# A gated-linear-attention layer with eight experts: GpSimd's weight remainders moved by a step, ScalarE's first rounded output put ahead of its second value copy, and new orders in the second and the last pair

## The chip, the cores and the metric

The kernel runs on one core of one Trainium2 chip. The metric is the device time of one execution in microseconds (us). Three timed runs of the kernel before gave a median of 269.22 us (269.09 to 269.51). The profile was taken from one further execution, of 269.49 us.

## The reference

Input are 16 sequences of 128 token numbers. All arithmetic is float32.

```
h  = base_weight.T[x] + lora_A[x] @ lora_B                # 16 x 128 x 256
y  = layernorm(h)
q, k, v = y@Wq, y@Wk, y@Wv                                # 4 heads; dk 64, dv 128
gk = log_sigmoid(y @ gk_w1 @ gk_w2 + gk_b2) / 16
b  = cumsum of gk inside each chunk of 64 tokens
chunk:  o = (q*exp(b)/8) @ H + (causal (q*exp(b)/8) @ (k*exp(-b)).T) @ v
        H = exp(b_last).T * H + (k*exp(b_last-b)).T @ v
o  = o / rms(o) * g_norm_w * silu(y@Wg)
h  = h + o @ Wo
# 8 experts; expert e takes 16 tokens of each sequence
h  = h + (silu(z@w1[e]) * (z@w3[e])) @ w2[e],  z = layernorm(h)    # F = 704
```

## The kernel before, in words

Every float32 matrix product is made of three products of rounded numbers: each operand is split into a rounded high part and a remainder (`x_hi`, `x_lo`), and `split_mm` (L1139 to L1146) sums high by high, high by low and low by high in a PSUM bank. A high part is a copy by ScalarE (L542); a remainder is a subtraction by VectorE, or, for the experts' first weights, by GpSimd (L456, L460, L531).

**Pairs and steps.** The sixteen sequences are worked on in eight pairs (0 to 7; t is the sequence inside a pair). There are eight steps, i = 0 to 7, and each of the five engines has its own `step(i)`, an order written by hand. In step i the engines work on up to four pairs: `en` = i+1 (embedding and first layernorm), `fw` = i (projections, decay), `bk` = i-1 (scores times values, gating, transposition of the gated output), `cc` = i-2 (output projection, second layernorm). Engines wait for one another by semaphores alone. ScalarE and VectorE run the steps 3 to 6 as one hardware loop; TensorE and GpSimd have all steps written out.

**Around a step's end.** TensorE ends a step with the second v projection (`v_proj(fw, 1)`), the transposition of the gated output of the first sequence (`o_transpose(bk, 0)`, L1237), the second output gate (`output_gate(fw, 1)`) and `o_transpose(bk, 1)`. The next step opens with the transposition of the normed x (L1296), whose bank 3 is the bank from which the gated output of the first sequence was read: it waits for `o_low(bk, 0)` (L866), VectorE's remainder. Ahead of that remainder VectorE makes the first norm of the next pair (`first_normed(en)`, L833, two TENSOR_SCALAR from SBUF to SBUF) and the scaled q and k (`gated_qk(fw)`, L932 and L935). `o_low(bk, 0)` needs ScalarE's `o_high(bk, 0)`, and this the transposition.

**The v bank.** Both v projections of a pair use bank 5 (the last pair's second one bank 7), so `v_proj(fw, 1)` waits for ScalarE's `v_copy(fw, 0)` (L1231). The scores of a pair write bank 5 too and wait for `v_copy(fw, 1)`.

**GpSimd.** Its step: two gathers of embeddings for pair i+2 (L444, indirect DMAs, only up to i = 5), `second_rstd(cc)`, `head_scales(bk, 0)` and `(bk, 1)` (L485, L488), `first_rstd(en)` (L493, L496), and in the steps 2 to 7 `split_first(cc)`: the remainders of chunk c = i-2 of the first expert's weights (L456 and L460), after ScalarE's `split_high(i)` made the high parts.

**The closing.** Behind the loop each engine has a written-out order for the last pair L = 7 and the pair before, M = 6. In the last step (`late(fw)`) ScalarE and TensorE have orders of their own. At the end the second layernorm of pair 6 (`second_residual(M)` L914, `second_norm(M)` L820 and L828) and that of pair 7 lead to the inputs of the experts, and TensorE begins the first expert when `x2lo_done` says that the last remainder is there (L1415).

**The experts.** Eight experts follow; TensorE runs products, and ScalarE, VectorE and GpSimd split the weights of the next expert beside them.

Of the kernel before, what the change touches and what calls it, by code (L numbers as in the profile page):

```python
# [29 lines left out]
FC = -(-F // P)  # L30
# [36 lines left out]
def layer_kernel(nc, ids, table, w_attn, w_o, low_rank, g_norm, w13, w2,  # L67
# [5 lines left out]
    with ctx:  # L73
# [160 lines left out]
        def on(j):  # L234

            return not isinstance(j, int) or 0 <= j < NP
# [52 lines left out]
        def first_chunk(i):  # L289
            return not isinstance(i, int) or 0 <= i - 2 < FC  # L290
# [128 lines left out]
        def _(pool):  # L419
# [19 lines left out]
            def gather(j):  # L439
                if j > 1:  # L440
                    for t in range(2):
                        pool.wait_ge(gathered[t], 16 * (j - 1))
                for t in range(2):
                    nc.gpsimd.indirect_dma_start(  # L444
                        Hres[:, 2 * j + t, :], None, table,
                        bass.IndirectOffsetOnAxis(ap=ids_ok[:, 2 * j + t:2 * j + t + 1], axis=0)).then_inc(
                            of(j, open_gathered[t], gathered[t]), 16)
# [50 lines left out]
            def step(i):  # L498
                en, bk, cc = i + 1, i - 1, i - 2
                if i == 0:  # L500

                    pool.wait_ge(wa_v_in, 16)
                    pool.wait_ge(wa_g_in, 16)
                if i + 2 < NP:
                    gather(i + 2)
                if on(cc):
                    second_rstd(cc)
                if on(bk):
                    head_scales(bk, 0)
                    head_scales(bk, 1)  # L510
                if on(en):
                    first_rstd(en)
                if first_chunk(i):
                    split_first(cc)

            for i in range(NP):
                step(i)

            for t in range(2):
                head_scales(NP - 1, t)  # L520
            wait_apart(pool, mv2_done, NP - 1, pool_passed)
# [18 lines left out]
        def _(act):  # L540
# [104 lines left out]
            def step(i):  # L645
                en, fw, bk, cc = i + 1, i, i - 1, i - 2
                second = isinstance(i, int) and i == 1
                if not opened(fw) and not second:
                    x_high(fw)
                    table_set(TABLE_LN_EXP)  # L650
                parts = rank_parts(i)
                act.wait_ge(lrx_done, i + 2)
                need(act, lora_done, least(i + 1, NP))
                need(act, z_done, i)
                if parts.start == 0:
                    last = copy(lr_x[0:RANK, 0, :], lr_ps[0:RANK, 0, :])
                if parts.stop == 2:
                    last = copy(lr_x[0:RW, 1, :], lr_ps[:, 1, :])
                last.then_inc(lrx_hi_done, 1)
                act.wait_ge(lrx_hi_done, i + 2)  # L660
                copy(lr_x[3 * BLK:3 * BLK + RANK, parts, :], lr_x[0:RANK, parts, :].bitcast(f32)).then_inc(lrx_dup_done, 1)
                if second:
                    table_set(TABLE_LN_EXP)
                if opened(fw):
                    act.wait_ge(wa_v_in, 16)
                    copy(wa_hi[:, :, WQKG - RANK:], wa_raw[:, :, WQKG:]).then_inc(wa_hi_done, 1)
                    act.wait_ge(wa_g_in, 16)
                    copy(wa_hi[:, :, WQK - RANK:WQKG - RANK], wa_raw[:, :, WQK:WQKG]).then_inc(wa_hi_done, 1)
                log_sigmoid(fw)
                if opened(fw):  # L670
                    v_copy(fw, 0)
                    decays(fw)
                    v_copy(fw, 1)
                    x_high(en)
                    table_set(TABLE_SILU)
                    silu(fw, 0)
                    silu(fw, 1)
                    return
                square(bk, 0)
                if on(cc):  # L680
                    second_normed(cc)
                if late(fw):
                    decays(fw)
                    table_set(TABLE_SILU)
                    square(bk, 1)
                    v_copy(fw, 0)
                    x2_high(cc)
                    v_copy(fw, 1)
                    split_high(i)
                    return  # L690
                square(bk, 1)
                if first_chunk(i):
                    split_high(i)
                decays(fw)
                v_copy(fw, 0)
                table_set(TABLE_SILU)
                silu(fw, 0)
                if on(cc):
                    x2_high(cc)
                v_copy(fw, 1)  # L700
                o_high(bk, 0)
                silu(fw, 1)
                o_high(bk, 1)

            steps(act, step)


            L, M = NP - 1, NP - 2
            square(L, 0)
            o_high(M, 0)  # L710
            square(L, 1)
            silu(L, 0)
            silu(L, 1)
            o_high(M, 1)
            table_set(TABLE_LN_EXP)
            o_high(L, 0)
            o_high(L, 1)
# [62 lines left out]
        def _(dve):  # L780
# [211 lines left out]
            def step(i):  # L992
                en, fw, bk, cc = i + 1, i, i - 1, i - 2
                if not opened(fw):
                    dve.wait_ge(xhi_done, fw + 1)
                    nc.vector.tensor_tensor(x_lo[:, :, :].rearrange("p k n -> p (k n)"), xt_ps[:, :],
                                            x_hi[:, :, :].rearrange("p k n -> p (k n)").bitcast(f32),
                                            ALU.subtract).then_inc(xlo_done, 1)
                if on(i - 3):
                    x2_low(i - 3)  # L1000
                if on(bk):
                    mask_scores(bk)
                parts = rank_parts(i)
                dve.wait_ge(lrx_hi_done, i + 2)
                nc.vector.tensor_tensor(lr_x[2 * BLK:2 * BLK + RANK, parts, :], lr_ps[0:RANK, parts, :],
                                        lr_x[0:RANK, parts, :].bitcast(f32), ALU.subtract).then_inc(lrx_lo_done, 1)
                if opened(fw):
                    wa_low(2, slice(WQKG, WCOLS))
                    wa_low(3, slice(WQK, WQKG))
                    first_residual(en)  # L1010
                    first_stats(en)
                    log_sigmoid(fw)
                    first_aggr(en)
                    running_sums(fw)
                    first_normed(en)
                    gated_qk(fw)
                    return
                if on(cc):
                    second_residual(cc)
                    second_norm(cc)  # L1020
                if isinstance(i, int) and i == 1:
                    split_wo()
                log_sigmoid(fw)
                if late(fw):
                    running_sums(fw)
                    sums(bk, 0)
                    gated_qk(fw)
                    sums(bk, 1)
                    return
                first_residual(en)  # L1030
                sums(bk, 0)
                running_sums(fw)
                first_stats(en)
                sums(bk, 1)
                gated(bk, 0)
                first_aggr(en)
                gated(bk, 1)
                first_normed(en)
                gated_qk(fw)
                o_low(bk, 0)  # L1040
                o_low(bk, 1)

            steps(dve, step)
# [1 line left out]


            L, M = NP - 1, NP - 2
            x2_low(M - 1)
            mask_scores(L)
            gated(M, 0)  # L1050
            gated(M, 1)
            sums(L, 0)
            o_low(M, 0)
# [2 lines left out]
            o_low(M, 1)  # L1056
            gated(L, 1)
            o_low(L, 0)
            second_residual(M)
            o_low(L, 1)  # L1060
            second_norm(M)

            def close_h2(t):
# [72 lines left out]
        def _(pe):  # L1136
# [151 lines left out]
            def step(i):  # L1288
# [81 lines left out]
                    q_and_k(fw)  # L1370
                v_proj(fw, 0)
                if late(fw):
                    xt2(cc)
                    v_proj(fw, 1)
                    return
                output_gate(fw, 0)
                if on(cc):
                    xt2(cc)
                v_proj(fw, 1)
                if on(bk):  # L1380
                    o_transpose(bk, 0)
                output_gate(fw, 1)
                if on(bk):
                    o_transpose(bk, 1)

# [4 lines left out]

            L, M = NP - 1, NP - 2
            scores(L)
            output_gate(L, 0)
            values(L, 0)
            values(L, 1)
            o_transpose(M, 0)
            output_gate(L, 1)
            o_transpose(M, 1)
            output_projection(M, 0).then_inc(closing["half_wo"], 1)
            o_transpose(L, 0)  # L1400
            output_projection(M, 1).then_inc(wo_done, 1)
            o_transpose(L, 1)
            for t in range(2):
                output_projection(L, t, close_wo[t]).then_inc(closing["wo"], 1)
            keep_warm(7)
# [119 lines left out]
```

## Time and profile before

| | before |
|---|---|
| median of three runs | 269.22 us (269.09 to 269.51) |
| profiled execution | 269.49 us, of which the span from the first to the last instruction is 267.8 us |
| TensorE matmul busy | 247.0 us (92%) |
| VectorE, ScalarE, GpSimd busy | 196.9 us (74%), 186.7 us (70%), 123.8 us (46%) |
| start of the steps 1 to 7 (first transposition of x) | 26.27, 44.58, 63.32, 82.08, 100.84, 119.60, 138.36 us |
| start of the first expert | 170.86 us |
| mean granted clock of TensorE | 0.994 |

The profile is one execution. Engine names in it: PE is TensorE, PEld its weight loads, DVE is VectorE, ACT is ScalarE, POOL is GpSimd, SP issues most DMAs. A start is in us from the span's start. ScalarE and VectorE let an instruction begin a little before the one ahead has ended, so durations in a row sum to slightly more than the time that passes.

### The profile page before, as it was taken

Reading aid. Unit: us, or ns where it says so; the run is one execution under the profiler, and the core shown is the slowest. Engines: PE = TensorE matmul, PEld = TensorE weight load, DVE = VectorE, ACT = ScalarE, POOL = GpSimd, SP = SyncE. Lnnn points to the kernel's source line nnn. Section 1 sums busy time; section 2 is a strip of 40 time slices with the busy share of each in tenths; the row PEclk is TensorE's granted clock in tenths of the full one; section 3 lists DMA queues with packets and bytes.
Section 4 is the critical chain, followed back from the end, with each engine's and each line's share of the span. In section 5 each row is a group of like instructions: output and inputs, shape, how many; then the busy total and the mean of one; then the engine's idle time right before and its main releaser. Section 6 shows DMA issues by size and latency. Waiting matters only on the chain. (4 is left out here: it accounts for less than half of the span.)

```text
span 267.8 us, 5910 instructions
## 1 busy us (share of the span) xinstructions
PE 247.0 (92%) x1912; PEld 228.8 (85%) x1912; DVE 196.9 (74%) x446; ACT 186.7 (70%) x388; POOL 123.8 (46%) x150
## 2 busy tenths in 40 slices
PE   5599979998998989989989899999999999999995
PEld 5487858986987968969969699899999999999994
DVE  5648887797897897987987698456766757676653
ACT  4365966595695695776875854887877778777741
POOL 3415244174282481550731451077765767676500
PEclk9999997999999999999999999999999999999999
DMA  3687273002102102100101001495759495650211
GB/s 121 93 298 301 45 292 87 23 18 43 39 4 42 42 0 42 42 0 0 42 0 29 13 1 42 151 358 162 227 187 324 155 331 180 251 198 0 82 39 39
DMA packets 11673, 29.06 MB, mean 109 GB/s; under 512 B 1408, under 2 KB 6272, under 8 KB 11648
## 3 DMA queue, kind: packets, MB, share of 16 engines
q1 hardware_dynamic: 10880, 26.51, 29.0%
q0 software_dynamic: 768, 2.23, 4.7%
q8 instruction: 15, 0.25, 0.4%
q14 instruction: 10, 0.08, 0.1%
HBM read 24.54 MB, written 4.19 MB: 107 GB/s over the span
## 5 line engine op out<-in xcount | busy, mean ns | idle before, releaser
L531 POOL TENSOR_TENSOR e_lo<-raw,e_hi 128x512 fp32r<-128x512 f32 (+1 forms) x42 | 54.7, 1309 | 30.8 <-ACT e_hi L542 30.7
L1143 PE MATMUL bank<-x_hi,e_hi 128*128 128x256 f32 x176 | 49.3, 280 | 0.1
L1145 PE MATMUL bank<-x_hi,e_lo 128*128 128x256 f32 x176 | 49.1, 279 | 0.0
L1144 PE MATMUL bank<-x_lo,e_hi 128*128 128x256 f32 x176 | 49.1, 279 | 0.0
L542 ACT ACTIVATE e_hi<-raw 128x512 fp32r<-128x512 f32 (+2 forms) x96 | 47.2, 498 | 0.0
L1107 DVE TENSOR_TENSOR bank<-am,bank 128x256 f32<-128x256 f32 (+1 forms) x48 | 20.6, 430 | 25.9 <-ACT am L760 24.0
L1143 PEld LDWEIGHTS bank<-x_hi,e_hi 128*128 128x128 f32 x176 | 33.3, 189 | 0.3 <-DVE x_lo L1079 0.3
L542 ACT ACTIVATE o_hi<-bank 128x256 fp32r<-128x256 f32 (+1 forms) x64 | 28.1, 439 | 7.4 <-DVE bank L1107 4.5
L1144 PEld LDWEIGHTS bank<-x_lo,e_hi 128*128 128x128 f32 x176 | 33.0, 188 | 0.0
L1145 PEld LDWEIGHTS bank<-x_hi,e_lo 128*128 128x128 f32 x176 | 33.0, 188 | 0.0
L760 ACT ACTIVATE am<-bank 128x256 f32<-128x256 f32 (+1 forms) x48 | 18.3, 382 | 18.3 <-PE bank L1145 17.7
L1143 PE MATMUL bank<-wa_hi,x_hi 128*128 128x512 f32 x64 | 27.4, 428 | 2.4 <-ACT v_sb L542 1.8
L1444 PE MATMUL bank<-e_hi,o_hi 128*128 128x256 f32 x96 | 26.5, 280 | 0.7 <-DVE o_hi L1115 0.7
L1445 PE MATMUL bank<-e_lo,o_hi 128*128 128x256 f32 x96 | 26.3, 278 | 0.0
L1145 PE MATMUL bank<-wa_hi,x_lo 128*128 128x512 f32 x64 | 25.7, 401 | 0.0
L1144 PE MATMUL bank<-wa_lo,x_hi 128*128 128x512 f32 x64 | 25.5, 399 | 0.0
L475 POOL TENSOR_SCALAR veps<-mv 128x2 f32<-128x2 f32 x6 | 1.2, 192 | 51.0 <-DVE mv L828 51.0
L444 POOL DMA_INDIRECT Hres<-table,ids_ok x16 | 17.2, 1074 | 15.0 <-DMA raw<-w_attn 8.7
L545 ACT ACT_TABLE_LOAD x18 | 23.1, 1283 | 1.1 <-PEq L1515 0.8
L1447 PE MATMUL bank<-e_hi,o_lo 128*128 128x256 f32 x80 | 22.2, 278 | 0.0
L1115 DVE TENSOR_TENSOR o_lo<-bank,o_hi 128x256 fp32r<-128x256 f32 x40 | 17.0, 425 | 5.7 <-ACT o_hi L542 2.3
L860 DVE SCALAR_TENSOR_TENSOR og<-bank,rr,sg 128x128 f32<-128x128 f32 x64 | 17.8, 343 | 1.9 <-POOL rr L488 1.9
(131 smaller groups left out, 694.3 us busy)
## 6 DMA issues: line engine op xcount, KB each, us to landing
raw<-w SPq DMA_DIRECT2D x16, 768.0 KB, 5.3
raw<-w SPq DMA_DIRECT2D x8, 640.0 KB, 4.6
sg<-scratch SPq DMA_DIRECT2D x8, 256.0 KB, 4.5
scratch<-h SPq DMA_DIRECT2D x14, 128.0 KB
out<-v_sb SPq DMA_DIRECT2D x7, 256.0 KB, 3.9
raw<-w_attn SPq DMA_DIRECT2D x2, 512.0 KB, 7.3
raw<-w_attn SPq DMA_DIRECT2D x1, 528.0 KB, 4.0
raw<-w_o SPq DMA_DIRECT2D x1, 512.0 KB, 4.0
```

Source lines behind the costliest of these rows:

```text
L531: nc.gpsimd.tensor_tensor(e_lo[:, a:a + n], raw[1 - s][:, a:a + n], e_hi[:, a:a + n].bitcast(f32), ALU.subtract).then_inc(w13_lo_done, 1)
L542: return nc.scalar.activation(dst, src, ACT.Copy)
L545: act.add_instruction(mybir.InstLoadActFuncSet(name=nc.get_next_instruction_name(), engine=mybir.EngineType.Activation, act_func_set_id=n))
L760: nc.scalar.activation(s_act[0:r, w:w + ET], gu_ps[c % 3][0:r, 0:ET], ACT.Silu).then_inc(act_done, 1)
L860: last = nc.vector.scalar_tensor_tensor(og[:, t, cols], o_bank(j, t)[:, cols], rr[:, t, h:h + 1], sg[:, t, cols], ALU.mult, ALU.mult)
L1107: nc.vector.tensor_tensor(product(c), s_act[0:r, w:w + ET], up, ALU.mult).then_inc(mul_done, 1)
L1143: mm(out, wh, xh, start=k == 0, stop=False)
L1144: mm(out, wh, xl, start=False, stop=False)
L1145: last = mm(out, wl, xh, start=False, stop=k == n - 1)
L1444: mm(y, h_hi[:, h], e_hi[:, a:a + D], start=c == 0, stop=False)
L1445: last = mm(y, h_hi[:, h], e_lo[:, a:a + D], start=False, stop=c == FC - 1)
L1447: last = mm(y, h_lo[:, h], e_hi[:, a:a + D], start=False, stop=False)
```

## The change

GpSimd no longer makes the remainders of chunk i-2 at the end of step i. In step i it makes those of chunk i-3, after the gathers of that step and ahead of `second_rstd`, in the steps 3 to 7; the last chunk follows behind the loop. ScalarE puts `o_high(bk, 0)` ahead of `v_copy(fw, 1)` in the steps 1 to 6. In step 1, ScalarE puts `v_copy(1, 0)` ahead of the second square, VectorE puts `o_low(0, 0)` ahead of `gated_qk(1)`, and TensorE puts `o_transpose(0, 0)` behind the second output gate. In the last step and the closing the orders of ScalarE, VectorE and TensorE are new; among other things the transposition of the second norm of pair 5 (`xt2`) goes behind the last scores, `o_transpose(L, 1)` goes ahead of `output_projection(M, 1)`, and VectorE's `second_residual(M)` goes behind `o_low(L, 1)`.

```diff
 # GpSimd
                 if i + 2 < NP:
                     gather(i + 2)
+                if first_chunk(i - 1):
+                    split_first(i - 3)
                 if on(cc):
                     second_rstd(cc)
...
                 if on(en):
                     first_rstd(en)
-                if first_chunk(i):
-                    split_first(cc)
             for i in range(NP):
                 step(i)
+            split_first(FC - 1)
             for t in range(2):
                 head_scales(NP - 1, t)
 # ScalarE
                 square(bk, 0)
+                if late(fw):
+                    decays(fw)
+                    square(bk, 1)
+                    v_copy(fw, 0)
+                    second_normed(cc)
+                    v_copy(fw, 1)
+                    x2_high(cc)
+                    table_set(TABLE_SILU)
+                    split_high(i)
+                    return
+                if second:
+                    v_copy(fw, 0)
                 if on(cc):
                     second_normed(cc)
-                if late(fw):
-                    decays(fw)
-                    table_set(TABLE_SILU)
-                    square(bk, 1)
-                    v_copy(fw, 0)
-                    x2_high(cc)
-                    v_copy(fw, 1)
-                    split_high(i)
-                    return
                 square(bk, 1)
                 if first_chunk(i):
                     split_high(i)
                 decays(fw)
-                v_copy(fw, 0)
+                if not second:
+                    v_copy(fw, 0)
                 table_set(TABLE_SILU)
                 silu(fw, 0)
                 if on(cc):
                     x2_high(cc)
+                o_high(bk, 0)
                 v_copy(fw, 1)
-                o_high(bk, 0)
                 silu(fw, 1)
                 o_high(bk, 1)
...
             L, M = NP - 1, NP - 2
+            o_high(M, 0)
             square(L, 0)
-            o_high(M, 0)
             square(L, 1)
             silu(L, 0)
+            o_high(M, 1)
             silu(L, 1)
-            o_high(M, 1)
 # VectorE
-                gated_qk(fw)
-                o_low(bk, 0)
+                if isinstance(i, int) and i == 1:
+                    o_low(bk, 0)
+                    gated_qk(fw)
+                else:
+                    gated_qk(fw)
+                    o_low(bk, 0)
                 o_low(bk, 1)
...
             L, M = NP - 1, NP - 2
+            gated(M, 0)
+            mask_scores(L)
             x2_low(M - 1)
-            mask_scores(L)
-            gated(M, 0)
             gated(M, 1)
...
             o_low(L, 0)
+            o_low(L, 1)
             second_residual(M)
-            o_low(L, 1)
             second_norm(M)
 # TensorE
                 v_proj(fw, 0)
                 if late(fw):
-                    xt2(cc)
                     v_proj(fw, 1)
                     return
...
                 v_proj(fw, 1)
-                if on(bk):
+                if on(bk) and fw > 1:
                     o_transpose(bk, 0)
                 output_gate(fw, 1)
+                if on(bk) and fw == 1:
+                    o_transpose(bk, 0)
                 if on(bk):
                     o_transpose(bk, 1)
...
             scores(L)
-            output_gate(L, 0)
+            xt2(M - 1)
+            o_transpose(M, 0)
             values(L, 0)
             values(L, 1)
-            o_transpose(M, 0)
+            output_gate(L, 0)
+            o_transpose(M, 1)
             output_gate(L, 1)
-            o_transpose(M, 1)
             output_projection(M, 0).then_inc(closing["half_wo"], 1)
             o_transpose(L, 0)
+            o_transpose(L, 1)
             output_projection(M, 1).then_inc(wo_done, 1)
-            o_transpose(L, 1)
```

## Rows read from the trace of the kernel before

**Rows 1.** Waits of TensorE, 15 to 140 us: total us, times, longest us.

```profile
PE bank L1296 <- DVE o_lo L866: 6.1, 5, 1.3
PE bank L1143 <- ACT v_sb L542: 1.8, 1, 1.8
```

**Rows 2.** Windows: us, busy us of each engine (x instructions), granted clock, DMA.

```profile
40.00:43.00 3.00, 3.00 (x10) 2.40 (x10) 2.75 (x8) 2.15 (x4) 2.35 (x5) 0.50 0.29 119
...
82.08:100.84 18.76, 17.47 (x130) 15.61 (x131) 15.96 (x34) 13.86 (x24) 9.35 (x15) 1.00 0.14 30
...
170.86:267.80 96.94, 93.56 (x800) 93.15 (x800) 60.83 (x154) 69.19 (x181) 54.73 (x42) 1.00 0.53 183
```

**Rows 3.** Timeline, end of step 4, GpSimd and VectorE: start, us, instruction [idle before <-releaser].

```profile
96.71 1.29 POOL L456 TENSOR_TENSOR e_lo<-raw,e_hi 128x512 fp32r<-128x512 f32 x1
97.96 0.80 POOL L460 TENSOR_TENSOR e_lo<-raw,e_hi 128x256 fp32r<-128x256 f32 x1
...
96.78 2.12 DVE L833 TENSOR_SCALAR xn<-Hres,mv,rstd 128x256 f32 x2
100.03 1.27 DVE L866 TENSOR_TENSOR o_lo<-bank,o_hi 128x512 fp32r<-128x512 f32 x2
```

**Rows 4.** Timeline, end of step 4, TensorE and ScalarE.

```profile
97.19 0.60 PE L1237 MATMUL bank<-ident,og 128*128 128x128 f32 x4
99.03 0.60 PE L1237 MATMUL bank<-ident,og 128*128 128x128 f32 x4
100.84 0.63 PE L1296 MATMUL bank<-ident,xn 128*128 128x128 f32 x4 [1.22 <-DVE o_lo L866]
...
98.40 0.62 ACT L542 ACTIVATE o_hi<-bank 128x512 fp32r<-128x512 f32 x1
```

**Rows 5.** Timeline, step 1, ScalarE and TensorE.

```profile
36.45 0.60 ACT L561 ACTIVATE sq<-bank 128x512 f32<-128x512 f32 x1 [1.52 <-DVE ss L851]
38.60 0.58 ACT L542 ACTIVATE v_sb<-bank 128x512 f32<-128x512 f32 x1
...
39.23 0.50 PE L1143 MATMUL bank<-wa_hi,x_hi 128*128 128x512 f32 x1 [1.77 <-ACT v_sb L542]
44.58 0.60 PE L1296 MATMUL bank<-ident,xn 128*128 128x128 f32 x4
```

**Rows 6.** Timeline, step 1, VectorE and GpSimd.

```profile
40.25 1.12 DVE L860 SCALAR_TENSOR_TENSOR og<-bank,rr,sg 128x128 f32<-128x128 f32 x4 [0.31 <-POOL rr L488]
41.31 0.79 DVE L833 TENSOR_SCALAR xn<-Hres,mv,rstd 128x256 f32<-128x256 f32 x2
...
41.45 1.08 POOL L444 DMA_INDIRECT Hres<-table,ids_ok  x1 [0.17 <-issue]
```

**Rows 7.** Timeline, behind the last step: remainders of chunk 5 beside the mask.

```profile
153.83 1.29 DVE L843 TENSOR_TENSOR am<-bank,mask 128x512 f32<-128x512 f32 x2
...
154.16 0.74 POOL L456 TENSOR_TENSOR e_lo<-raw,e_hi 128x256 fp32r<-128x256 f32 x1
```

**Rows 8.** Timeline, closing, TensorE, VectorE and ScalarE.

```profile
152.63 1.16 PE L1262 MATMUL bank<-qg,kg 64*128 64x128 f32 x16 [1.06 <-ACT v_sb L542]
161.42 0.36 PE L1143 MATMUL bank<-wo_hi,o_hi 128*128 128x256 f32 x1
162.87 0.60 PE L1237 MATMUL bank<-ident,og 128*128 128x128 f32 x4
...
161.19 1.11 DVE L860 SCALAR_TENSOR_TENSOR og<-bank,rr,sg 128x128 f32<-128x128 f32 x4
163.06 0.69 DVE L914 TENSOR_TENSOR h<-Hres,bank 128x512 f32<-128x512 f32 x1
164.13 0.69 DVE L866 TENSOR_TENSOR o_lo<-bank,o_hi 128x512 fp32r<-128x512 f32 x1 [0.38 <-ACT o_hi L542]
164.74 0.74 DVE L820 BATCH_NORM_STATS2 stats<-h 128x6 f32<-128x256 f32 x2
...
163.50 0.60 ACT L542 ACTIVATE o_hi<-bank 128x512 fp32r<-128x512 f32 x1 [1.30 <-PE bank L1237]
```

## The prediction

> **What bounds the kernel now.** I read the windows by stage first. The experts take 96.94 us of the span, and TensorE is busy for 93.56 us of it at full clock; the change touches nothing there, so they count as fixed [rows 2]. A steady step takes 18.76 us, of which TensorE is busy for 17.47 us; VectorE has 15.96 us of work in it, ScalarE 13.86, GpSimd 9.35 [rows 2]. So TensorE's order sets a step, and what can be won is what it waits for. The waits name two places [rows 1]: the transposition of x that opens a step waits for VectorE's `o_low` five times (at the ends of the steps 2 to 6), 6.1 us in all, and one projection waits once, 1.8 us, for the v copy. The second wait has a tail: the granted clock is 0.50 in the window 40 to 43 us right behind it, the lower of the two levels (1.2 GHz for 2.4), and 1.00 in a step such as 82.08 to 100.84 us [rows 2].
>
> The timeline of step 4 then says why `o_low` is late. VectorE's two norms take 2.12 us there, from 96.78 to 98.90; GpSimd's two remainders run from 96.71 to 98.76 [rows 3]. In step 1, where there is no remainder, the same two norms take 0.79 us [rows 6]. VectorE is held for 2.12 - 0.79 = 1.33 us per step by GpSimd's subtraction. Behind the norms come `gated_qk` and the first `o_low`, 100.03 to 100.70, and TensorE begins at 100.84, 0.14 us later [rows 3, 4].
>
> The Trainium skill has a rule for this: SBUF — State Buffer, section "SBUF: two separate sides", says that VectorE and GpSimd share one pair of ports, which goes for a whole instruction to whoever takes it first, and that a VectorE instruction with one input in PSUM is no party to it. The two durations of the norms agree with the first half. By the second half the mask and the `o_low` stay free beside the remainders, and the sum below would hold as it is; were it otherwise, the upper bound named for the mask would be paid three times.
>
> **Steps 2, 3 and 4: -4.0 us.** GpSimd now makes a chunk's remainders at the start of the following step, behind the two gathers. So behind `first_rstd` it is a gather that stands beside VectorE's norm. Step 1 shows just this: gather at 41.45, norms at 41.31, and these take 0.79 us [rows 6]; the gather takes 1.08 us, hidden, as its rows are wanted a step later. The norms end 1.33 us sooner. The remainders come behind two gathers, some 2.5 us later, when VectorE is at `o_low`, `x_lo` and the mask, all reading PSUM. Cost beside the mask: two masks take 1.29 us from 153.83 while GpSimd subtracts from 154.16 [rows 7], and I take nothing. Bounds: nothing, or the full 1.29 + 0.80 us of the two subtractions [rows 3]. GpSimd itself has time: it is busy for half a step and the remainders are wanted only by the experts.
>
> With `o_low` 1.33 us sooner it would start at 98.70. It needs `o_high(bk, 0)`, which now starts at 98.40 and ends at 99.02 [rows 4], 0.3 us too late; so ScalarE's new order matters. The transposition is issued at 97.19 and ends at 97.79; ahead of the v copy `o_high` starts at about 97.9 and ends at 98.5. The v copy slips by 0.5 us, with nothing behind it that is due: its reader is the scores of the next step, 2 us after that step's start. Transposition of x: 98.70 + 0.67 + 0.14 = 99.51. TensorE's own order would let it start 0.36 us behind the last transposition of the output, at 99.39 [rows 4] (0.36 us being a transposition's issue, with 1.48 us for the gate between 97.19 and 99.03). So 0.12 us of the wait stay, and the step gains 100.84 - 99.51 = 1.33 us.
>
> Which steps get this? The remainders of the chunks 0, 1 and 2 move from the ends of the steps 2, 3 and 4 behind the gathers of the steps 3, 4 and 5. But gathers stop after step 5. In steps 6 and 7 nothing stands ahead of the remainders of chunks 3 and 4, so they start right behind `first_rstd` of the steps 5 and 6, as now, beside the norms. Two of the five waits stay whole. 3 x 1.33 = 4.0 us. The new order of ScalarE is worth nothing there.
>
> **Step 1: -1.75 us.** The second square waits until 36.45 for a sum, 1.52 us idle [rows 5]; the v copy (0.58 us) goes into this hole. TensorE then goes on at about 37.4, where it now stops (39.23 - 1.77), instead of 39.23: v projection 1.48, gate 1.48 and transposition 0.36, at full clock, end the issue of `o_transpose(0, 0)` at 40.75. From here VectorE bounds: the second gating ends at 40.25 + 1.12 = 41.37 [rows 6], so `o_transpose(0, 1)` is at 41.42 and could be followed by x at 41.78. The norms end at 42.10 and overlap the next by 0.08; `o_low(0, 0)`, now directly behind them, takes 0.67, hand-over 0.14: 42.83, in place of 44.58 [rows 5]. That is 1.75 us of the 1.77 + about 1.5 us (3 us at half clock) that stood there; two shorter waits, 0.7 and 0.8 us, eat the rest. Bounds: 0 if the slow clock stays, 44.58 - 41.78 = 2.8 us if `o_low` were not late. Moving `gated_qk(1)` back by 0.6 us leaves it 0.8 us of room before the scores.
>
> The Trainium skill, TensorE: Matmul & The Clock Gate, section "What's actually happening", says that the gate passes half or all pulses by how busy the array was of late, with nothing between. The clock of 0.50 behind the wait of 1.77 us agrees. That the two new waits may together call it up again is the second rival.
>
> **Last pair and closing: +0.7 us.** The last scores wait 1.06 us for a v copy until 152.63 [rows 8]; without `xt2`, a table load and the second square's late place ahead of it, I have them at about 151.1. This is not kept, because the mask, the values, ScalarE's table load, split and rounding, and two GpSimd powers stand in a chain: I have the last gating (161.19 to 162.30 now) end some 0.8 to 1.0 us earlier, at 161.4. Now the last transposition stands at 162.87 behind a projection issued at 161.42; afterwards the transposition (0.36) goes first at 161.45, the projection (1.45, and 0.17 until it ends) behind it, and `o_high(L, 1)` waits for the end of the projection, at about 163.45 to 163.55 against 163.50 [rows 8]. So `o_low(L, 1)` stays at 164.13, give or take 0.1. But `second_residual(M)`, now at 163.06 in the hole ahead of it, comes behind it, and `second_norm(M)` (164.74) is late by its 0.61 us; the chain from there over ScalarE's norm to the first expert has no slack. I take +0.7. Bounds: last gating not earlier at all, +0.9 +0.6 = +1.5; earlier by the whole 1.5 us, the projection M is then bound by TensorE's own order and the sum is about 0.
>
> **Sum.** -4.0 - 1.75 + 0.7 = -5.05. The profiled execution of 269.49 us would become 264.4, the median, 0.27 lower, 264.2 us.
>
> **Rivals.**
> - *GpSimd's gather holds the norms as its remainder did.* For it: a gather is GpSimd work with writes to SBUF. Against: 0.79 us in step 1 with the gather beside. Then the 4.0 us go: 268.2 us. Chance 0.05.
> - *TensorE's clock falls once more, in step 2.* For it: two waits of 0.7 and 0.8 us within 2.2 us, nearly the 1.77 us that brought 0.50 before. Against: the five waits of 1.2 us, and that of 1.06 us ahead of the last scores, brought no such stretch. Price 3 us at half clock, 1.5 us: 265.7 us. Chance 0.17.
> - *All five waits go.* It would need something else ahead of the remainders in the steps 6 and 7; I see nothing. 2 x 1.33 more: 261.5 us. Chance 0.06.
> - *Slower: ScalarE's queue.* `o_high(bk, 0)` now waits for TensorE's transposition with the v copy, the silu of the second gate and `o_high(bk, 1)` queued behind it. If this transposition comes late, all three do, and x_hi of the next step with them. It decides from a transposition later than about 98.1 (97.79 + 0.3) on; to lose, the six steps must lose over 0.85 us each. At 1 us each: 264.2 + 6 = 270.2 us. For it: the rounding waits for TensorE, the copy did not. Against: the gating that the transposition needs is done early, and 97.19 is TensorE's own pace. Chance 0.04.
> - *The closing alone misses*, by as much as its bounds: 263.5 to 265.0 us; it is inside the forecast's own range.
>
> **How the numbers follow.** My forecast has 0.68: 264.2, its own range 263.2 to 265.1. The range of 8 in 10 takes in the clock rival with the closing's upper bound, 266.3, and below the larger gain of step 1, 2.8 for 1.75, 263.1; I take 262.8 to 266.3. About 0.2 us is what can be told from no change. Only the ScalarE rival is slower: 0.04; same 0.02; faster 0.94.
>
> **What would show it.** Right: the waits for `o_low` at the ends of the steps 2, 3 and 4 at 0.2 us or less, those of 5 and 6 still 1.2 us; steps of 17.4 us, then two of 18.8; norms of 0.8 us and then of 2.1 us; no wait for the v copy in step 1, step 2 beginning at 42.8 and clock 1.00 in it; the distance from the transposition of step 7 to the first expert 33.1 us for 32.5. Wrong: norms over 1.5 us beside a gather, masks over 1.5 us beside a remainder, a clock of 0.5 behind 43 us, or ScalarE idle ahead of `o_high(bk, 0)` for over 0.5 us.

## The result: 265.14 us for 269.15, and the profile after

The changed kernel took 265.14 us (median of four runs, 265.05 to 265.15), the kernel before 269.15 us (269.08 to 269.51) beside it. The ratio is 0.9848, with a 95% interval of 0.9831 to 0.9865. A second comparison on another chip gave 264.74 against 268.92 us, ratio 0.9839 (0.9826 to 0.9853). So the change is worth 4.0 to 4.2 us. I had forecast 264.2 us: the direction held and so did the range of 8 in 10, and the gain was 4 us where I had 5. The forecast's own narrow range ended at 265.1 us, so the first median lies on its edge and the second inside it.

The profiled execution took 265.05 us, its span is 263.3 us. First its waits of TensorE (15 to 140 us; total us, times, longest), to be held against [rows 1]:

```profile
PE bank L1306 <- DVE o_lo L872: 3.1, 3, 1.2
PE bank L1247 <- DVE og L866: 0.8, 1, 0.8
...
PE bank L1153 <- DVE wa_lo L813: 0.5, 1, 0.5
```

The wait for the v copy is gone, and of the five waits for `o_low` at the ends of the steps 2 to 6 two are left; the third in the row is a new one of 0.75 us at the end of step 1, as is that of 0.77 us for the gating (og). The lines have moved by a few: L1306 is the transposition of x, L1247 that of the gated output, L872 `o_low`, L839 the norms. The two new waits, TensorE:

```profile
41.66 0.66 PE L1247 MATMUL bank<-ident,og 128*128 128x128 f32 x4 [0.77 <-DVE og L866]
43.06 0.63 PE L1306 MATMUL bank<-ident,xn 128*128 128x128 f32 x4 [0.75 <-DVE o_lo L872]
```

The steps by the starts of that transposition, us (the last column is the stretch from the transposition of step 7 to the first expert; the opening is the time ahead of step 1):

```
            opening  step 1  step 2  step 3  step 4  step 5  step 6  closing  experts
before       26.27   18.31   18.74   18.76   18.76   18.76   18.76   32.50    96.94
after        26.49   16.57   17.44   17.47   17.41   18.75   18.75   33.53    96.89
difference   +0.22   -1.74   -1.30   -1.29   -1.35   -0.01   -0.01   +1.03    -0.05
```

The sum is -4.5 us, the difference of the two spans (267.8 and 263.3 us). Three things are to be seen: the steps 2, 3 and 4 gain and the steps 5 and 6 do not; step 1 gains 1.74 us; and the closing gives 1.03 us back. The windows of the changed kernel show the same with the load beside it (us, busy us of TensorE, its weight loads, VectorE, ScalarE, GpSimd, each with its instructions; granted clock, DMA):

```profile
26.49:43.06 16.57, 14.52 (x103) 12.35 (x103) 14.53 (x30) 14.02 (x23) 7.15 (x10) 1.00 0.46 152
...
77.97:95.38 17.41, 17.33 (x133) 15.60 (x131) 14.63 (x33) 13.80 (x25) 9.29 (x15) 1.00 0.14 32
95.38:114.13 18.75, 17.48 (x133) 15.60 (x131) 16.12 (x34) 14.61 (x26) 9.07 (x14) 1.00 0.10 24
```

In step 4 (77.97 to 95.38) TensorE is busy for 17.33 of 17.41 us: it has become its own bound. VectorE's busy time fell from 15.96 us [rows 2] to 14.63. In step 5 (95.38 to 114.13) it is 16.12 us. The timeline says why, and answers [rows 3]. The end of step 4, and then that of step 5, VectorE and GpSimd:

```profile
92.65 0.79 DVE L839 TENSOR_SCALAR xn<-Hres,mv,rstd 128x256 f32 x2
94.56 0.67 DVE L872 TENSOR_TENSOR o_lo<-bank,o_hi 128x512 fp32r<-128x512 f32 x1
96.21 0.69 DVE L872 TENSOR_TENSOR o_lo<-bank,o_hi 128x512 fp32r<-128x512 f32 x1 [0.98 <-ACT o_hi L544]
96.82 0.68 DVE L1002 TENSOR_TENSOR x_lo<-bank,x_hi 128x512 fp32r<-128x512 f32 x1
...
92.79 1.07 POOL L444 DMA_INDIRECT Hres<-table,ids_ok  x1 [0.17 <-issue]
95.15 1.28 POOL L456 TENSOR_TENSOR e_lo<-raw,e_hi 128x512 fp32r<-128x512 f32 x1
96.39 0.74 POOL L460 TENSOR_TENSOR e_lo<-raw,e_hi 128x256 fp32r<-128x256 f32 x1
...
110.06 2.13 DVE L839 TENSOR_SCALAR xn<-Hres,mv,rstd 128x256 f32 x2
...
109.99 1.29 POOL L456 TENSOR_TENSOR e_lo<-raw,e_hi 128x512 fp32r<-128x512 f32 x1
111.24 0.81 POOL L460 TENSOR_TENSOR e_lo<-raw,e_hi 128x256 fp32r<-128x256 f32 x1
```

With a gather beside them the norms take 0.79 us, with a remainder 2.13. The remainders themselves take nearly the same time in both places. In their new place (95.15 to 97.13) the first `o_low`, for which TensorE waited, is all but done (94.56 to 95.23). Beside them stand the second `o_low` (96.21) and an `x_lo` (96.82), which take 0.69 and 0.68 us, as without a remainder. The mask begins only at 98.66, when they are done, and so it was not put to the test here; in [rows 7] it stands beside one at no cost.

### The profile page after: what moved, and what is told of

Same layout as the page of the kernel before. It is cut to its first block and busy times, and to the rows that moved or that the text cites. A ratio compares the mean times of both kernels' runs of the same rounds, so it can differ in the third digit from the quotient of the medians.

```text
span 263.3 us, 5910 instructions
## 1 busy us (share of the span) xinstructions
PE 245.7 (93%) x1912; PEld 228.2 (87%) x1912; DVE 193.0 (73%) x446; ACT 186.9 (71%) x388; POOL 123.1 (47%) x150
## 5 line engine op out<-in xcount | busy, mean ns | idle before, releaser
L1153 PE MATMUL bank<-wa_hi,x_hi 128*128 128x512 f32 x64 | 26.6, 416 | 0.7 <-DVE wa_lo L813 0.5
L1457 PE MATMUL bank<-e_hi,o_hi 128*128 128x256 f32 x96 | 26.5, 280 | 0.7 <-DVE o_hi L1125 0.7
L444 POOL DMA_INDIRECT Hres<-table,ids_ok x16 | 16.6, 1034 | 15.1 <-DMA raw<-w_attn 8.3
```

What stands on the lines that cost most here:

```text
L1153: mm(out, wh, xh, start=k == 0, stop=False)
L1457: mm(y, h_hi[:, h], e_hi[:, a:a + D], start=c == 0, stop=False)
```

## Experiments: which edit does what

Theory: the gain is VectorE's norms freed of GpSimd's subtractions in three steps, plus the edits of step 1; the closing costs what `second_residual(M)` costs behind `o_low(L, 1)`, and more because of TensorE's order there. Rivals: ScalarE's new order matters by itself or not at all; the closing is long for another edit; TensorE's clock rather than an order makes the difference.

The step lengths and the closing repeat to some 0.1 us between profiles, the openings do not (26.2 to 27.6 us), so verdicts on an edit rest on the steps it touches. Of the nine executions of the kernel before beside the runs that are compared with 269.39 us, five had a mean granted clock of 0.993 or 0.994; the four at 0.998 or above took 268.92 to 269.11 us. So the ratios against 269.39 can be low by up to 0.15%. In each of the two other comparisons one of the nine had such a clock, and the median is 268.96 and 268.92 us.

### GpSimd's edit alone

```diff
 # kernel before
                 if i + 2 < NP:
                     gather(i + 2)
+                if first_chunk(i - 1):
+                    split_first(i - 3)
...
-                if first_chunk(i):
-                    split_first(cc)
...
+            split_first(FC - 1)
```

> The kernel before with GpSimd's edit alone (remainders of chunk i-3 at the start of step i). Theory: the norms of the steps 2, 3 and 4 fall from 2.1 to 0.8 us, but ScalarE still copies v first: step 2 is 17.44 us long as in the changed kernel, the steps 3 and 4 17.8 us, the steps 5 and 6 18.76 us, step 1 18.31 us, the closing 32.5 us: 3.2 us less than before. Rival: without ScalarE's edit the gain is under 1 us.

265.84 us against 268.96, ratio 0.9888 (0.9873 to 0.9903). Steps 1 to 6: 17.68, 17.43, 17.81, 17.82, 18.77, 18.76; closing 32.50. All lengths came as expected but one: step 1, which this edit doesn't touch, took 17.68 us where the profile of before has 18.31. Its clock was full there: the window of 40 to 43 us in this profile, which has 0.50 in [rows 2], reads here

```profile
40.00:43.00 3.00, 3.00 (x18) 2.37 (x16) 2.80 (x8) 2.29 (x5) 2.35 (x5) 1.00 0.33 136
```

The wait for the v copy was the same (1.75 us), followed by one of 0.87 us for `o_low`. So about the same wait is followed by the half clock in one profile and not in the other; this turned out to be a part of my error.

### Step 1's edits alone

ScalarE's `v_copy(1, 0)` ahead of the second square and `o_high(0, 0)` ahead of `v_copy(1, 1)`, VectorE's `o_low(0, 0)` ahead of `gated_qk(1)`, TensorE's `o_transpose(0, 0)` behind the second gate, all on the kernel before.

```diff
 # kernel before, ScalarE
+                if second:
+                    v_copy(fw, 0)
...
 # VectorE
+                if isinstance(i, int) and i == 1:
+                    o_low(bk, 0)
+                    gated_qk(fw)
+                else:
+                    gated_qk(fw)
+                    o_low(bk, 0)
```

> The kernel before with the edits of step 1 alone on ScalarE, VectorE and TensorE. Theory: step 1 falls from 18.31 to 16.5 us with a granted clock of 1.00, everything else stands: 1.8 us less than before. Rival: the gain of step 1 needs the other edits, or step 2 takes it back by its wait: under 0.5 us.

267.85 us against 268.96, ratio 0.9956 (0.9941 to 0.9971). Step 1 took 16.58 us, all others what they took before. The step is as forecast; the time is 1.1 us less and not 1.8, which fits 17.68 - 16.58 = 1.1, the gain over a step 1 at full clock.

### ScalarE's old order in the steps 2 to 6

```diff
 # changed kernel
-                o_high(bk, 0)
+                if second:
+                    o_high(bk, 0)
                 v_copy(fw, 1)
+                if not second:
+                    o_high(bk, 0)
                 silu(fw, 1)
```

> The changed kernel with ScalarE's old order in the steps 2 to 6: v_copy(fw, 1) ahead of o_high(bk, 0). Theory: in the steps 2, 3 and 4 o_low then waits for o_high and is about 0.36 us late, 1.1 us in all: median 266.2 us, the steps 17.8 instead of 17.44 us; nothing in the steps 5 and 6. Rival: the order on ScalarE is worth nothing, 265.1 us.

265.63 us against 269.39, ratio 0.9854 (0.9832 to 0.9876). Steps 1 to 6: 16.49, 17.47, 17.79, 17.81, 18.76, 18.76. Steps 3 and 4 lose 0.36 us each, step 2 nothing: 0.7 us and not 1.1. VectorE in step 4 shows the wait, with the norms as fast as in the changed kernel:

```profile
93.68 0.79 DVE L842 TENSOR_SCALAR xn<-Hres,mv,rstd 128x256 f32 x2
...
95.95 0.69 DVE L875 TENSOR_TENSOR o_lo<-bank,o_hi 128x512 fp32r<-128x512 f32 x1 [0.29 <-ACT o_hi L544]
```

In step 2 of this profile `o_high` starts at 59.62 us, 15.90 us into the step, against 16.32 in step 4 (95.30 - 78.98): it is ready in time there, so the order is free.

### GpSimd waits for the norms in the steps 6 and 7

```diff
 # changed kernel
                 if first_chunk(i - 1):
+                    if i > NP - 3:
+                        pool.wait_ge(xn_done, i + 1)
                     split_first(i - 3)
```

> The changed kernel, and GpSimd waits in the steps 6 and 7, where no gather stands ahead of the remainders, for the norms of that step's pair before it makes them. Theory: the two waits for o_low at the ends of the steps 5 and 6 are the same collision as the other three; the norms fall from 2.1 to 0.8 us, the steps from 18.75 to 17.42 us, 2 x 1.33 = 2.7 us in all, median 262.5 us. Rival: with no gather in these steps another chain ends them, and a step gains under 0.5 us: 264.3 us or more.

262.20 us against 269.39, ratio 0.9726 (0.9707 to 0.9746). Steps 5 and 6 fell from 18.75 to 17.36 us. At the end of step 5, VectorE, then GpSimd:

```profile
111.04 0.74 DVE L841 TENSOR_SCALAR xn<-Hres,mv,rstd 128x256 f32 x2
...
111.86 1.30 POOL L456 TENSOR_TENSOR e_lo<-raw,e_hi 128x512 fp32r<-128x512 f32 x1 [0.85 <-DVE xn L841]
113.11 0.74 POOL L460 TENSOR_TENSOR e_lo<-raw,e_hi 128x256 fp32r<-128x256 f32 x1
```

The norms take 0.74 us without anything on GpSimd, so the gather beside them costs 0.05. The edit alters nothing but the time at which GpSimd starts, so the collision is shown to be the cause of these two waits. The same collision made all five; the change removed three, because in the other two steps no gather stands ahead of the remainders.

### The closing: the whole, and two edits of it

The last step and the closing of the kernel before, on all three engines, in the changed kernel:

```diff
 # changed kernel; ScalarE, VectorE and TensorE take the orders of before
             scores(L)
-            xt2(M - 1)
-            o_transpose(M, 0)
+            output_gate(L, 0)
             values(L, 0)
...
-            o_low(L, 1)
             second_residual(M)
+            o_low(L, 1)
```

> The changed kernel with the last step and the closing of the kernel before on ScalarE, VectorE and TensorE. Theory: the new orders as a whole cost 1.03 us, so the stretch from the transposition of step 7 to the first expert is 32.5 us again and the median 264.1 us. Rival: the stretch is longer for what the earlier steps hand over, and stays at 33.5 us.

263.79 us against 268.96, ratio 0.9810 (0.9795 to 0.9825); the closing took 32.49 us. The new orders cost 1.0 us, and nothing of it is handed over from the earlier steps.

`second_residual(M)` alone put back:

```diff
 # changed kernel
             o_low(L, 0)
+            second_residual(M)
             o_low(L, 1)
-            second_residual(M)
```

> The changed kernel with one line of VectorE's closing put back: second_residual(M) stands ahead of o_low(L, 1) again. Theory: in the changed kernel the residual stands behind o_low(L, 1) and is followed by its own statistics, so the chain to the first expert pays its 0.61 us and about 0.2 us more, since the statistics now wait for the end of the instruction right ahead of them. Put back, the stretch from the opening transposition of step 7 to the first expert falls from 33.53 to 32.7 us, and the median from 265.14 to 264.3 us. Rival: the closing is longer for TensorE's or ScalarE's new order alone, and the residual is hidden: 33.5 us, 265.1 us.

263.88 us against 269.39, ratio 0.9799 (0.9777 to 0.9822). Closing 32.66 us, 0.87 less. VectorE of the changed kernel, to be held against [rows 8]:

```profile
158.85 0.69 DVE L872 TENSOR_TENSOR o_lo<-bank,o_hi 128x512 fp32r<-128x512 f32 x1 [2.13 <-ACT o_hi L544]
159.46 0.68 DVE L920 TENSOR_TENSOR h<-Hres,bank 128x512 f32<-128x512 f32 x1
160.28 0.75 DVE L826 BATCH_NORM_STATS2 stats<-h 128x6 f32<-128x256 f32 x2
```

and with the residual back:

```profile
157.77 0.69 DVE L920 TENSOR_TENSOR h<-Hres,bank 128x512 f32<-128x512 f32 x1 [1.45 <-PE bank L1155]
158.46 0.69 DVE L872 TENSOR_TENSOR o_lo<-bank,o_hi 128x512 fp32r<-128x512 f32 x1
159.07 0.74 DVE L826 BATCH_NORM_STATS2 stats<-h 128x6 f32<-128x256 f32 x2
```

VectorE stands idle 2.13 us ahead of `o_low(L, 1)`. The residual needs the end of TensorE's projection and could begin only 25.24 us after step 7's transposition (157.77 - 132.53), which is about 158.1 in the changed kernel; put back, it fills the last 0.7 us of that hole, and `o_low(L, 1)` starts 25.93 us after the transposition for 25.97. In the changed kernel it waits its turn behind `o_low(L, 1)`. The statistics follow the instruction ahead by 160.28 - 159.46 = 0.82 us where they read its result, and by 159.07 - 158.46 = 0.61 us where they do not: 0.21 us on top of the residual's own 0.61.

TensorE's projection alone put back:

```diff
 # changed kernel
             o_transpose(L, 0)
-            o_transpose(L, 1)
             output_projection(M, 1).then_inc(wo_done, 1)
+            o_transpose(L, 1)
```

> The changed kernel with one pair of TensorE's closing put back: output_projection(M, 1) stands ahead of o_transpose(L, 1) again. Theory: TensorE idles 0.74 us ahead of that transposition, and ScalarE's o_high(L, 1) waits for the end of the projection behind it until 158.22 us; with the projection in the hole it begins at 157.2 us, and all behind it is 1.0 us sooner: stretch 32.5 us, median 264.1 us. Rival: the gating is the bound and the chain over VectorE hides it: 33.5 us, 265.1 us.

264.02 us against 269.39, ratio 0.9795 (0.9776 to 0.9814). Closing 32.43 us, 1.10 less. TensorE and ScalarE of the changed kernel:

```profile
156.06 0.66 PE L1247 MATMUL bank<-ident,og 128*128 128x128 f32 x4 [0.74 <-DVE og L866]
...
158.22 0.60 ACT L544 ACTIVATE o_hi<-bank 128x512 fp32r<-128x512 f32 x1 [2.22 <-PE bank L1155]
```

and ScalarE with the projection put back:

```profile
156.71 0.60 ACT L544 ACTIVATE o_hi<-bank 128x512 fp32r<-128x512 f32 x1 [1.18 <-PE bank L1247]
```

TensorE waits 0.74 us with the projection behind the waiting transposition, and ScalarE's rounding waits 2.22 us for the end of that projection. With the projection ahead, the last rounding starts 24.24 us after step 7's transposition (156.71 - 132.47) instead of 25.34.

### Both, with GpSimd's wait: the fastest kernel

The three edits above together.

```diff
 # changed kernel
+                    if i > NP - 3:
+                        pool.wait_ge(xn_done, i + 1)
...
             o_low(L, 0)
+            second_residual(M)
             o_low(L, 1)
-            second_residual(M)
...
-            o_transpose(L, 1)
             output_projection(M, 1).then_inc(wo_done, 1)
+            o_transpose(L, 1)
```

> The changed kernel with three edits together: second_residual(M) ahead of o_low(L, 1), output_projection(M, 1) ahead of o_transpose(L, 1), and GpSimd's wait for the norms in the steps 6 and 7. Theory: the two closing edits take away 0.9 and 1.1 us of one chain and add up, since the residual then fits while VectorE waits for o_high(L, 1): stretch 31.6 us; with 2.75 us of the steps 5 and 6 the median is 260.4 us. Rival: both edits of the closing win the same time: stretch 32.4 us, 261.3 us.

260.19 us against 268.96 (260.03 to 260.61, five runs), ratio 0.9675 (0.9662 to 0.9688). Closing 31.66 us: 1.87 less than the changed kernel, where the single edits gave 0.87 and 1.10. They add up; steps 5 and 6 took 17.47 and 17.36. The closing shows one thing more: with the orders of before it takes 32.49 us, and 31.66 where every new order but these two is kept. So the rest of the new closing gains 0.83 us, and these two edits, which cost 1.87, hid it. This is 8.8 us faster than the kernel before and, by the repetition of the changed kernel below (264.74 us, on another chip), about 4.6 us faster than that.

### Step 1 and the clock

VectorE's old order in step 1:

```diff
 # changed kernel, VectorE, step 1
-                    o_low(bk, 0)
-                    gated_qk(fw)
+                    gated_qk(fw)
+                    o_low(bk, 0)
```

> The changed kernel with gated_qk(1) ahead of o_low(0, 0) in VectorE's step 1, as before. Theory: o_low is 1.2 us later (two instructions of 0.6), and nothing hides it: step 1 is 17.7 us for 16.5, 1.2 us in all. Rival: step 2 takes it back, since ScalarE and VectorE have slack there: under 0.3 us.

267.44 us against 268.92, ratio 0.9944 (0.9929 to 0.9959): 2.7 us above the changed kernel's 264.74 beside it, where 1.2 were expected. The profiled execution took 265.93 us, its step 1 was 17.69 us, as expected, with a wait of 1.95 us for `o_low`. That is also the length that step 1 has at full clock without any of its edits (17.68 in the run with GpSimd's edit alone). So ScalarE's and TensorE's edits of step 1 are worth nothing there without VectorE's order; what VectorE's order is worth without the v copy moved was not tried. The four other executions took 267.36 to 267.63 us at a mean clock of 0.993 or 0.994. One further execution was profiled.

> Once more the changed kernel with gated_qk(1) ahead of o_low(0, 0), for a profile: four of its five executions took 267.4 to 267.6 us at a mean clock of 0.994, the profiled one 265.9 us at 1.00. Theory: its single wait of 1.95 us for o_low at the end of step 1 brings TensorE's lower clock behind it, so step 2 begins at half clock and takes about 19 us instead of 17.4. Rival: the lower clock of these executions stands in the opening, ahead of 17 us, and has nothing to do with the wait.

267.26 us, mean clock 0.993; the one execution of the kernel before beside it took 270.91 us at 0.987, and the two single times are not compared. Step 1 was 17.68 us and step 2 18.84 us, where the other profile has 17.47. The waits and the windows, this execution:

```profile
41.27 0.66 PE L1247 MATMUL bank<-ident,og 128*128 128x128 f32 x4 [0.76 <-DVE og L866]
43.88 1.09 PE L1306 MATMUL bank<-ident,xn 128*128 128x128 f32 x4 [1.95 <-DVE o_lo L872]
...
36.00:40.00 4.00, 4.00 (x19) 3.23 (x18) 3.78 (x11) 3.48 (x6) 3.12 (x4) 1.00 1.00 408
40.00:43.00 3.00, 1.17 (x9) 0.70 (x7) 2.91 (x8) 2.51 (x5) 2.35 (x5) 1.00 0.30 117
43.00:44.00 1.00, 0.12 (x1) 0.15 (x2) 1.00 (x3) 0.00 (x0) 0.61 (x1) 0.78 0.76 131
44.00:47.00 3.00, 3.00 (x15) 3.00 (x16) 1.02 (x2) 1.88 (x2) 0.00 (x0) 0.50 0.24 49
```

The array was busy 1.17 us of the three ahead of 43 us, and right behind it the granted clock is 0.50 for 3 us, 1.2 GHz for 2.4. The lower clock follows the wait, as the theory had it, and costs 1.4 us there (18.84 - 17.47). But the wait is not single, as I had it: a wait of 0.76 us for the gating stands 0.66 us ahead of it, in this profile and in the other (0.78 and 1.95). The times of the four executions without a profile, 1.4 to 1.7 us above the one at full clock, fit a half clock in step 2, though their mean clock alone doesn't say where it fell. TensorE: Matmul & The Clock Gate of the Trainium skill says, in "What's actually happening", that the gate goes by how busy the array was of late. That these two waits were followed by it, by the mean clock in five executions of six, fits.

TensorE's old order in step 1, on the fastest kernel:

```diff
 # fastest kernel, TensorE
-                if on(bk) and fw > 1:
+                if on(bk):
                     o_transpose(bk, 0)
                 output_gate(fw, 1)
-                if on(bk) and fw == 1:
-                    o_transpose(bk, 0)
```

> The fastest kernel so far with TensorE's old order in step 1: o_transpose(0, 0) ahead of output_gate(1, 1). Theory: VectorE's second gating, norms and o_low bound the end of step 1, so TensorE's order there is worth nothing: step 1 16.5 us, median within 0.2 us of 260.2. Rival: the edit of TensorE is a part of the gain of step 1, since the transposition now waits 1.2 us for the first gating and pushes the gate behind it: step 1 17.0 us or more.

260.58 us against 268.92, ratio 0.9700 (0.9678 to 0.9721); the single runs are 259.99 and 260.23 us at clocks of 0.999 and 1.00, and 260.94 and 261.61 us at 0.993. Step 1 was 16.49 us in the profile, so the order is worth nothing there, as expected: its waits are 1.00 us for the first gating and 0.52 us for `o_low`. The median is 0.4 us above 260.2, outside the 0.2 expected. Whether the two executions at the lower clock come of the order is not settled: neither has a profile, and other kernels have had a low clock in the opening (below).

The changed kernel again:

> The changed kernel once more, beside the kernel before on the same chip. Theory: the kernel before has executions with a mean clock near 0.994, which take 0.6 us or more longer than those at 0.998 or above (about 268.9 us), and the changed kernel's step 1 has no such tail; against the executions of before at full clock the change is worth 3.9 us, not the 4.4 us of the two profiled ones. Rival: the clock says nothing of the time, and the two kernels differ by 4.4 us at equal clock too.

264.74 us (264.57 to 264.78) against 268.92. Of the nine runs of before, the eight at 0.999 or above took 268.79 to 269.28 us, median 268.9, the one at 0.994 took 269.38. The changed kernel had 0.998 or above in all nine executions of the two comparisons. At equal clock it is worth 4.2 us: between the 3.9 of the theory and the 4.4 of the rival. With the stages of this second profile the sum at full clock is 17.68 - 16.49 = 1.19 for step 1 (17.68 being that of the run with GpSimd's edit alone), 3.95 for the steps 2 to 4, less 1.09 for the closing (33.59 for 32.50): 4.05.

## Why the prediction was right or wrong

- **The collision** (norms of 2.12 us for 0.79): right, in size and in mechanism. That the remainders would cost nothing in their new place was right too, though they stand there beside the second `o_low` and `x_lo` and not beside the mask. The steps 2, 3 and 4 gained 3.94 us for the 4.0 forecast; the opening transposition of step 5 began 0.13 us behind where TensorE alone would have it, as worked out.
- **Steps 5 and 6 gain nothing**: right, 18.75 us, waits of 1.20 and 1.12 us; the experiment that removes the collision there took 1.39 us off each.
- **ScalarE's order**: the mechanism was right, its share was 0.36 us in the steps 3 and 4 but nothing in step 2, where I had taken step 4 for all three. This did not enter the sum, which had the whole edit.
- **Step 1**: right in the profile, -1.74 for -1.75, with the two new waits of 0.77 and 0.75 us. Wrong for the time. I took the profile's step 1 with its half clock for the kernel's. Of 27 timed executions of before in the later comparisons, 20 had a mean clock of 0.998 or above, and a step 1 without its edits takes 17.68 us at full clock; over these the gain is 1.2 us (17.68 to 16.49, or 1.1 to 16.58 with the step's edits alone). From the profiled 269.49 us the term of 1.75 is right, but then no 0.27 us may come off for the median, since the half clock behind that offset is what the change removed. From the median of 269.22 us the term is 1.2. It is one error seen from two sides, and it is worth some 0.3 to 0.6 us. The price I gave the tail, 1.5 us, was high as well: 0.63 us was left of it (18.31 for 17.68), as VectorE's `o_low` would have held TensorE for 0.87 us anyway.
- **The closing**: mechanism right, size off, +1.03 for +0.7 (bounds 0 to 1.5). The last gating was some 0.8 us earlier, as worked out. Two terms were short. The last rounding is 0.20 us later than before, measured from step 7's transposition (25.34 for 25.14), where I had it unmoved; and the statistics wait 0.21 us for the end of the residual that they read. 0.61 + 0.20 + 0.21 = 1.02.
- **The opening** was 0.22 us longer in the profile of after; in the repetition it was 26.25 us. It belongs to the execution, not to the change.
- **Rivals**: a gather that holds the norms is out (0.05 us). Not all five waits went: two stayed, and the separate wait on GpSimd that removes them gives 262.20 us. The clock did not fall in step 2: two waits of 0.77 and 0.75 us left it at 1.00 there in all profiles, while behind 0.76 and 1.95 us in the same place it fell. So that rival looked at the right place; how much more waiting it would have taken was not tried. ScalarE was never idle over 0.3 us ahead of `o_high(bk, 0)` in the changed steps.

## What to carry to other kernels

When an instruction takes two or three times as long in some places as in others, look at what the other engines do at that moment, and move one of the two in the order; then check every step where the cover is missing, as the two steps without gathers here. Ahead of a wait in an in-order queue, ask for each instruction behind it whether it is ready: a residual that waits behind `o_low(L, 1)` and a projection that waits behind a transposition cost 0.9 and 1.1 us of a chain, and hid a gain of 0.8 us that the other new orders made. And before a stage of the profile is priced, look at its granted clock: if other runs of the same kernel have another mean clock, the stage's length is not the kernel's.

## What the hardware showed beyond expectation

- TensorE's clock behind the wait for the v copy in step 1 was at half in one profile (1.77 us, kernel before) and at full in another (1.75 us, GpSimd's edit alone). Behind waits of 0.76 and 1.95 us it was at half in one profile and at full in the other (0.78 and 1.95); by the mean clock five executions of six had the half.
- The same fall stood in the opening of two kernels that differ from the rest only later. The changed kernel with GpSimd's wait:

```profile
12.00:14.00 2.00, 2.00 (x10) 1.83 (x9) 1.61 (x5) 0.71 (x3) 0.00 (x0) 0.50 0.94 91
```

Here and with step 1's edits alone (0.50 in the same window) step 1 began at 27.58 and 27.02 us, and at 26.2 to 26.5 us in most other profiles; but one with a full clock had 27.23. The ends of the first gathers move from execution to execution, and what brings the lower clock there was not tried.
